# Gated linear attention stage: raw weights in buffers of their own, patches ahead of text, one norm for the first tile and the second batch, and another order of the bank keeps

## The edit

The raw weights get buffers of their own: the first two lie in memory that later holds decay sums and their exponentials, the others share the second batch's values, so that four pieces need no wait. The loads of the last two pieces and of the third and fourth batch's text move behind the store of the decay rows and the first loads of the sums, and their rounding and subtraction into the first unit. The embedding's weights are loaded by SyncE behind the patches, and VectorE turns to the patches ahead of the text. The first tile of the first batch and the whole second batch go through their logarithm, power and shift in succession. The second batch's tiles, its gate logits, and the second unit's query and gate projections are done ahead of the first unit (AHEAD). In every unit VectorE keeps the banks of `extra1` before the differences of the next unit, and in the last batch the first query projection moves into `extra1`. The diff is cut; the views of the raw buffers change in the same way everywhere.

```diff
     def extra1(u):
         s, p = divmod(u, PAIRS)
         if s + 1 == B:
-            return []
+            return projections(u + 1, KIND[2:3])
         if p == 0:
-            return [("x", t) for t in range((s + 1) * NCH, (s + 2) * NCH)]
+            return [("x", t) for t in range((s + 1) * NCH, (s + 2) * NCH)] if s > 0 else []
         if p == 1:
             return [("zt", s + 1)]
...
     def extra3(u):
         s, p = divmod(u, PAIRS)
-        return [("z", s + 1, n) for n in "AB"] if p == 0 and s + 1 < B else []
+        return [("z", s + 1, n) for n in "AB"] if p == 0 and 0 < s < B - 1 else []
 
     def projections(u, kinds):
         return [("proj", u, k, n) for k in kinds for n in "AB"] if u < U else []
 
-    PJ = [("patch", 0), ("patch", 1), ("x", 1), ("x", 2), ("emb", 0), ("x", 3), ("x", 4), ("emb", 1)]
-    PJ += [("V", 0, c) for c in range(1, NCH)] + [("z", 0, "A")] + [("proj", 0, k, "A") for k in KIND]
-    PJ += [("x", 0), ("z", 0, "B"), ("zt", 0), ("V", 0, 0)] + [("proj", 0, k, "B") for k in KIND[0:2]] + [("tri", 0)]
-    PJ += [("proj", 0, k, "B") for k in KIND[2:]] + [("rt", 0)]
+    def key_projections(u):
+        return projections(u + 1, KIND[0:2])
+
+    def query_projections(u):
+        if u == 0:
+            return []
+        return projections(u + 1, KIND[3:] if u // PAIRS + 1 == B else KIND[2:])
+
+    AHEAD = [("x", t) for t in range(NCH, 2 * NCH)] + projections(1, KIND[2:]) + [("z", 1, n) for n in "AB"]
+    PJ = [("patch", 0), ("patch", 1), ("emb", 0), ("emb", 1), ("x", 1), ("x", 2), ("x", 3), ("x", 4)]
+    PJ += [("V", 0, c) for c in range(1, NCH)] + [("z", 0, "A")] + [("proj", 0, k, "A") for k in KIND[0:2]]
+    PJ += [("x", 0), ("proj", 0, "q0", "A"), ("z", 0, "B"), ("proj", 0, "q1", "A"), ("zt", 0), ("proj", 0, "g", "A"), ("V", 0, 0)]
+    PJ += [("proj", 0, k, "B") for k in KIND[0:3]] + [("tri", 0), ("proj", 0, "q1", "B"), ("rt", 0), ("proj", 0, "g", "B")]
+    START = list(PJ) + AHEAD
+    PJ = list(START)
     for u in range(U):
-        PJ += extra1(u) + projections(u + 1, KIND[0:2]) + extra2(u) + projections(u + 1, KIND[2:]) + extra3(u)
+        PJ += extra1(u) + key_projections(u) + extra2(u) + query_projections(u) + extra3(u)
...
-        raw = [value[1][:].rearrange("p c n -> p (c n)")[:, s * KC * WIDE:(s + 1) * KC * WIDE] for s in two]
...
+        wide, spare = KC * WIDE, value[1][:].rearrange("p c n -> p (c n)")
+        raw = [held[:, 2 * SP:2 * SP + KC * HEADS * DV], held[:, 4 * SP:4 * SP + wide]]
+        raw += [spare[:, 0:wide], spare[:, wide:2 * wide], spare[:, 0:wide], spare[:, wide:wide + PAIRS * D]]
...
-                    if n >= 2:
+                    if n >= 4:
...
+                    if u == 1:
+                        sp.wait_ge(w_split, 1)
...
                 for t in two:
                     sp.dma_start(img[:, t], d["patches"][t * TP:(t + 1) * TP]).then_inc(img_loaded[t], 16)
+                sp.dma_start(w_patch, d["L0_tok_W"].rearrange("(k p) n -> p k n", p=P)).then_inc(w_patch_loaded, 16)
                 load_text(0)
                 load_raw(0)
                 load_raw(1)
                 load_text(1)
                 load_raw(2)
-                load_raw(3)
                 for t in two:
                     sp.wait_ge(emb_ready, t + 1)
                     for n in two:
                         sp.dma_start(m.rows[1:1 + NPATCH, (t * TB + n) * NCH], emb[n * NPATCH:(n + 1) * NPATCH, t]).then_inc(emb_placed, 16)
-                load_text(2)
-                load_text(3)
-                load_raw(4)
-                load_raw(5)
+                load_raw(3)
                 for u in range(U):
                     if u % PAIRS == 0:
                         store_rows(u // PAIRS)
                     load_sums(u)
+                    if u == 0:
+                        load_raw(4)
+                        load_raw(5)
+                    if u == 1:
+                        load_text(2)
+                        load_text(3)
...
-                for n in range(SPLITS):
+                def low_part(n):
+
                     pool.wait_ge(w_rounded, n + 1)
...
+                for n in range(4):
+                    low_part(n)
...
                                             ALU.mult).then_inc(query_dec_ready, 1)
+                    if u == 0:
+                        for n in range(4, SPLITS):
+                            low_part(n)
...
-                act.dma_start(w_patch, d["L0_tok_W"].rearrange("(k p) n -> p k n", p=P)).then_inc(w_patch_loaded, 16)
...
                     act.wait_ge(sums_loaded[u % 2], 16 * (u // 2 + 1))
+                    if u == 0:
+                        act.wait_ge(w_split, 2)
...
-                log_of_variance(0)
                 act.wait_ge(tlog_ready, 1)
                 nc.scalar.activation(trstd[:], trstd[:], ACT.Exp, scale=-0.5).then_inc(trstd_ready, 1)
+                log_of_variance(0)
                 power_of_variance(0)
                 for t in range(1, 4):
                     normalise(t)
                 round_weights(0)
-                for t in range(1, 3):
-                    round_x(t)
-                normalise(4)
-                round_weights(1)
-                for t in range(3, 5):
-                    round_x(t)
                 act.wait_ge(evar_ready, 1)
                 nc.scalar.activation(erstd[:], emv[:, :, 1], ACT.Ln, bias=m.eps[0:TP]).then_inc(elog_ready, 1)
                 act.wait_ge(elog_ready, 1)
                 nc.scalar.activation(erstd[:], erstd[:], ACT.Exp, scale=-0.5).then_inc(erstd_ready, 1)
+                round_x(1)
+                normalise(4)
+                for t in range(2, 5):
+                    round_x(t)
+                round_weights(1)
+                for n in (1, 2):
+                    log_of_variance(n)
+                for n in (1, 2):
+                    power_of_variance(n)
+                normalise(0)
+                for use in [("z", 0, "A")] + [("proj", 0, k, "A") for k in KIND[0:2]]:
+                    keep(use)
+                round_x(0)
+                keep(("proj", 0, "q0", "A"))
+                keep(("z", 0, "B"))
                 round_weights(2)
-                for use in [("z", 0, "A")] + [("proj", 0, k, "A") for k in KIND]:
-                    keep(use)
-                log_of_variance(1)
-                power_of_variance(1)
-                normalise(0)
-                round_x(0)
-                keep(("z", 0, "B"))
                 decay_logs(0)
-                for k in KIND:
+                keep(("proj", 0, "g", "A"))
+                for k in KIND[0:3]:
                     keep(("proj", 0, k, "B"))
-                keep(("rt", 0))
-                log_of_variance(2)
-                power_of_variance(2)
                 for t in range(NCH, NCH + NY):
                     normalise(t)
+                keep(("rt", 0))
+                keep(("proj", 0, "g", "B"))
+                for use in AHEAD:
+                    keep(use)
+                    if use[0] == "x" and use[1] + NY < 2 * NCH:
+                        normalise(use[1] + NY)
                 round_weights(3)
                 exponentials(0)
-                for n in range(4, SPLITS):
-                    round_weights(n)
...
-                    for use in projections(u + 1, KIND[0:2]):
+                    for use in key_projections(u):
                         keep(use)
                     if u + 1 < U:
                         exponentials(u + 1)
-                    for use in extra2(u) + projections(u + 1, KIND[2:]):
+                    for use in extra2(u) + query_projections(u):
...
                     for use in extra3(u):
                         keep(use)
+                    if u == 0:
+                        for n in range(4, SPLITS):
+                            round_weights(n)
...
+                counted = [0]
+
+                def take_statistics(tiles):
                     for t in tiles:
+                        counted[0] += 1
                         nc.vector.bn_stats(stats[:, t], m.rows[:, t]).then_inc(stats_ready, 1)
-                    dve.wait_ge(stats_ready, sum(len(range(TILES)[g]) for g in GROUPS[0:n + 1]))
-                    for t in tiles:
+
+                def aggregate(n):
+                    dve.wait_ge(stats_ready, counted[0])
+                    for t in range(TILES)[GROUPS[n]]:
                         last = nc.vector.bn_aggr(mv[:, t], stats[:, t])
                     last.then_inc(var_ready, 1)
+
+                def statistics(n):
+                    take_statistics(range(TILES)[GROUPS[n]])
+                    aggregate(n)
...
-                dve.wait_ge(txt_loaded[0], 48)
-                statistics(0, GROUPS[0])
...
-                shifts(0)
...
                     wait_taken(dve, ("patch", t))
                     nc.vector.tensor_tensor(xt[:, t], xg, spread(b1[:], 2, TP), ALU.add).then_inc(xt_ready, 1)
+                dve.wait_ge(txt_loaded[0], 48)
+                statistics(0)
...
```

(97 more changed lines are left out.)

## What the kernel has to compute

```python
h = tok(x, ...)      # layernorm of 72 + 72 patch rows of 768, times W, layernorm, + position; a class row ahead
h = concatenate([h, txt], axis=1)                 # 4 batches of 1 + 36 + 512 rows, 256 wide
h = h + gla(layernorm(h), Wq, Wk, Wv, Wo, Wg, bg, Wog)
...
q, k, v = x @ Wq, x @ Wk * DK ** -0.5, x @ Wv     # 8 heads, DK = 128, DV = 64
alpha = sigmoid((x @ Wg + bg) / 16)
state = alpha * state + k[:, None] * v[None, :]   # for each token in turn
out = einsum('bhk,bhkv->bhv', q, state)
return (out * sigmoid(x @ Wog)) @ Wo
```

## The kernel as it stood

| what | value |
|---|---|
| time, median of three runs | 964.61 us (962.74 to 964.98) |
| profiled execution: its own time, its span | 961.95 us, 960.2 us |
| busy in the span | PE 748.6, DVE 556.6, ACT 420.4, POOL 303.7 us |
| PE busy in 0 to 20, 20 to 40, 40 to 60 us | 0.00, 15.79, 10.83 us |
| PE busy in 60 to 80, 80 to 100, 100 to 120 us | 9.73, 0.00, 17.01 us |
| PE busy in 120 to 160, 160 to 200, 200 to 240, 240 to 280 us | 38.11, 31.83, 38.13, 31.83 us |
| PE busy in 280 to 320, 320 to 360, 360 to 400 us | 39.40, 35.62, 36.50 us |

### Its profile

One profiled execution on the slowest core, in us unless ns is written; L12 is line 12 of the kernel. 1 busy time (PEld: TensorE's weight loads), 2 busy tenths in 40 slices (PEclk: granted clock), 3 DMA queues, 4 the chain that ended last, 5 costly groups with the idle time before them and its releaser, 6 DMA issues. The chain is left out here.

```text
span 960.2 us, 15351 instructions
## 1 busy us (share of the span) xinstructions
PE 748.6 (78%) x5434; PEld 678.2 (71%) x5434; DVE 556.6 (58%) x1330; ACT 420.4 (44%) x793; POOL 303.7 (32%) x230
## 2 busy tenths in 40 slices
PE   0860799799979989974616999999159994899997
PEld 0650688698869889963615999999148883688884
DVE  2521464545544464534085999997177862477775
ACT  1453343534344333416504566665237761533330
POOL 2303211111111121113205888885487210411010
PEclk9985799899989999976556999999679998699999
DMA  5223101111110110007701322221422103400000
GB/s 150 70 70 93 25 20 30 24 25 29 44 24 2 49 24 25 1 2 226 263 0 45 88 89 89 85 84 58 135 61 62 44 24 87 143 17 28 17 17 18
DMA packets 50949, 57.38 MB, mean 60 GB/s; under 512 B 11491, under 2 KB 41283, under 8 KB 50747
## 3 DMA queue, kind: packets, MB, share of 16 engines
q1 hardware_dynamic: 42935, 44.24, 15.9%
q0 software_dynamic: 4960, 11.07, 4.3%
q10 hardware_dynamic: 2980, 1.10, 0.5%
HBM read 42.86 MB, written 13.38 MB: 59 GB/s over the span
## 5 line engine op out<-in xcount | busy, mean ns | idle before, releaser
L73 PE MATMUL front_pj<-front_x_hi,front_w_lo 128*128 128x330 f32 (+1 forms) x320 | 99.3, 310 | 12.5 <-DVE front_value L631 10.7
L74 PE MATMUL front_pj<-front_x_lo,front_w_hi 128*128 128x330 f32 (+1 forms) x320 | 95.9, 300 | 0.0
L75 PE MATMUL front_pj<-front_x_hi,front_w_hi 128*128 128x330 f32 (+1 forms) x320 | 95.7, 299 | 0.0
L1274 POOL DMA_INDIRECT ffn_arena<-y_dram,ffn_gate_source x50 | 67.5, 1351 | 42.9 <-DVE ffn_gate_source L1172 31.2
L411 POOL TENSOR_TENSOR front_scratch<-front_query_t,h 128x1100 f32<-128x1100 f32 x16 | 40.5, 2530 | 108.8 <-PE front_att L940 108.8
L73 PEld LDWEIGHTS front_pj<-front_x_hi,front_w_lo 128*128 128x128 f32 x320 | 62.6, 196 | 16.1 <-DVE front_value L631 12.6
L1282 POOL TENSOR_TENSOR ffn_w_lo<-ffn_raw,ffn_w_hi 128x1024 fp32r<-128x1024 f32 x25 | 59.9, 2397 | 25.4 <-ACT ffn_w_hi L1345 13.2
L2257 DVE SCALAR_TENSOR_TENSOR ffn_acc<-ffn_ob,ffn_gate_cw,ffn_acc 128x256 f32<-128x256 f32 (+1 forms) x126 | 60.9, 483 | 12.0 <-PE ffn_ob L75 8.3
L403 POOL TENSOR_TENSOR front_value_dec<-front_value,front_scratch 110x512 f32<-110x512 f32 x16 | 17.0, 1061 | 150.7 <-PE front_ts L924 123.2
L74 PEld LDWEIGHTS front_pj<-front_x_lo,front_w_hi 128*128 128x128 f32 x320 | 62.3, 195 | 0.2
L75 PEld LDWEIGHTS front_pj<-front_x_hi,front_w_hi 128*128 128x128 f32 x320 | 62.3, 195 | 0.0
(11 more groups left out here) (322 smaller groups left out, 2252.5 us busy)
## 6 DMA issues: line engine op xcount, KB each, us to landing
h<-decay_rows_dram SPq DMA_DIRECT2D x16, 550.0 KB, 4.9
ffn_raw<-in_L_ffn_W SPq DMA_DIRECT2D x16, 512.0 KB, 8.0
places_dram<-ffn_arena SPq DMA_DIRECT2D x25, 256.0 KB
y_dram<-ffn_arena SPq DMA_DIRECT2D x4, 550.0 KB
y_dram<-rows SPq DMA_DIRECT2D x4, 550.0 KB
ffn_raw<-in_L_ffn_expert_w SPq DMA_DIRECT2D x8, 256.0 KB, 5.4
ffn_h_rows<-y_dram SPq DMA_DIRECT2D x5, 384.0 KB, 7.2
out<-ffn_out SPq DMA_DIRECT2D x14, 128.0 KB
```

Source lines behind the costliest of these rows:

```text
L73: nc.tensor.matmul(out, w_lo, x_hi, start=first, stop=False)
L74: nc.tensor.matmul(out, w_hi, x_lo, start=False, stop=False)
L75: return nc.tensor.matmul(out, w_hi, x_hi, start=False, stop=last)
L1274: nc.gpsimd.indirect_dma_start(out=xg[i % NX][:, o], out_offset=None, in_=m.y_dram, in_offset=bass.IndirectOffsetOnAxis(ap=router.source[: ...
```

## Forecast, written ahead of the run

The prediction saw no throughput bound at the gated stage's start, only a chain of waits, with PE nearly full from 112 us on. Its terms, 9.5 + 12 + 6 + 4 + 4 = 35.5 us, gave 929 us, range 915 to 944.

## Timing with the edit

Run time went down by 4.8%.

The changed kernel takes 917.25 us (median of four runs, 915.4 to 923.46), against 964.35 us before (also four runs, the three of the table ahead among them): a ratio of 0.9521, with a 95% interval of 0.9492 to 0.9549. That is 47.1 us less.

What follows compares the result with a forecast made beforehand.

Steps and rivals of the forecast that it cites:

- the chain of waits at the start: Start of the gated stage: PE stands still for 30.12 us before 102.99, in waits across four engines and a queue.
- The four terms of the start: Claimed gains before and in the first units: store 9.5, splits and differences 12, patches 6, work done ahead 4 us.
- Term one: Decay rows' store, held in SyncE's queue by a weight load until 76.90: later raw loads behind it save about 9.5 us.
- Term two: After the first unit's probabilities: tiles turned in advance and GpSimd's splits behind the first unit save about 12 us.
- Term three: Patch normalisation no longer waits for the text: up to 10 us earlier, counted as 6 us.
- Term four: Second unit's projections fill the remaining gap while the sums travel: 4 of some 8 us, since attention then waits for states.
- Term five: Freeing banks before the differences and earlier projections of the last batch: 4 us.
- The rival: VectorE's early keeps wait for PE in nine units, 4.65 us each, 42 us: about 971 us; chance of slower 0.04.

## Looking back

### Why the prediction was right, and where its sum was off

The kernel took 917.25 us; 929 us was predicted, with 915 to 944 us as the range. The direction and the chain of waits at the start were right. The sum was 35.5 us and 47.1 us came. The four terms of the start come to 31.5 us, and the traces have 28.6 us there; the fifth was put at 4 us, less than a quarter of what it measured, and that is the whole shortfall. How the 28.6 us divide among the four terms is shown only in part, so that their sum came out so near may be partly luck.

**The main cause.** TensorE waits less in two places. At the start of the stage the chain of waits across the engines is shorter: the traces of the two kernels are 28.6 us apart at the end of the second unit. After that VectorE frees the projection banks ahead of the next unit's differences, which shortens eight units by 14.4 us in all, and in the last batch a query projection fills a wait, 4.6 us in three units. Together that is the 47.6 us by which the changed kernel leads at the end of the last unit but one.

No single edit brought this. With VectorE's keeps put back behind the differences, the changed kernel took 929.21 us, 12.0 us more, and TensorE again waited 7.9 us behind kept values and 10.5 us behind tiles, as in the kernel before. With SyncE's store of the decay rows put ahead of the last weight loads, and nothing else changed, the kernel before went from 964.65 to 954.74 us, 9.9 us less. The patches ahead of the text are worth 6.4 us, and the query projection in the last batch 6.4 us by the times and 4.6 us by the units.

**Term one, the store (9.5 us predicted, 9.9 measured).** SyncE issues transfers in the order of its program, so a weight load that waited for its buffer held a store whose data ScalarE began to write at 67.15 us, until 76.90 us. With the store moved ahead, the first differences started 9.4 us earlier, and 9.9 us came off the time.

**Term two, splits and differences (12 us predicted, 2.1 measured for the splits alone).** The prediction saw rightly that GpSimd's last two weight splits stood ahead of the second differences, and these ahead of the tiles. With the splits behind the first unit TensorE went on 7.5 us earlier. But the splits didn't vanish: they took 5.3 us on GpSimd in the second unit, ahead of its value scaling, and 2.1 us were left of the gain, measured on the kernel before with the store already first. The step that failed is that time won in a first unit was counted as won at the end. In the changed kernel the third load of the sums, which SyncE issues behind two batches of text, holds the same place: VectorE waits there until 95.62 us, and GpSimd's splits would have held it until 92.8 us without that load. That unit gives back 6.8 us: the low part of the mix, a unit's last step on VectorE, ends at 86.11 and 110.88 us in the first two units, and ended at 121.49 and 139.51 us before, so that the lead falls from 35.4 to 28.6 us.

**Term three, the patches (6 us predicted, 6.4 measured).** The decay rows came 11.1 us earlier. With the text put first again 7.7 us of that went, and 6.4 us of the time. The other 3.4 us belong to the rest of the new start, the common norm and the order of the keeps, which wasn't tried alone.

**Term four, work done ahead (4 us predicted, 2.8 measured, not separated from nothing).** The second unit's projections and the second batch's tiles, a stretch of 9.4 us on TensorE, were put into a wait for the sums. Without them the kernel took 920.05 us: TensorE then idled 11.54 us in that wait, but not the 5.9 us later ahead of the first attention, and the second unit ended 1.5 us later. The prediction was right that most of this work only changes the wait it stands in.

**Term five, banks and last batch (4 us predicted, 12.0 and 6.4 measured).** This is the mis-sized term. The prediction took TensorE to be nearly full from 112 us on, and priced this term as a remainder and not by the units. But in the kernel before TensorE was busy only 31.83 of 40 us from 160 to 200 us and again from 240 to 280 us, and in each of these stretches it waited 5.2 us for the banks of the tiles. Each differences pass takes 2.53 us of VectorE, and the keeping of the banks that TensorE needs next stood behind it. Units with projections of the next batch's values became 1.55 and 1.63 us shorter, units with the next batch's tiles 3.08 and 1.80 us. Six units carry values and two, after the first, carry tiles: 14.4 us over the eight in the traces. Of that 11.9 us stand at the stage's last add, because in the changed kernel's trace the last unit and the adds behind it took 2.8 us longer than with the keeps put back. TensorE's granted clock was 0.65 in that last unit against 0.77, both means of the levels of 1.2 and 2.4 GHz; in the unit before it the clock was 1.00 in both, with TensorE busy 14.9 of 15.1 us. The last batch's units went from 16.63 to 15.10 us because a projection that needs nothing of the unit fills the wait for the probabilities.

**The rival, that VectorE would wait for TensorE in nine units and lose up to 42 us,** did not come: no unit became longer by it, and the unit that carries neither values nor tiles takes 17.99 us with either order. The differences are needed only in the next unit and had slack; the banks had none.

**What stays open.** The parts as measured add up to 9.9 + 2.1 + 6.4 + 12.0 + 2.8 + 6.4 = 39.6 of 47.1 us. Two were measured on the kernel before and four on the changed one, so they needn't add up. The traces tell where the rest lies. After the second unit the 14.4 and 4.6 us are the whole growth of the lead, so the rest lies in the start: of the 28.6 us at the end of the second unit, the store brings 8.4, the patches 7.7, the splits 1.7 and the work done ahead 1.5 us, which leaves 9.4 us. That the tiles of the second batch no longer stand behind the second differences, which the prediction had counted in term two, and the common norm are the likeliest holders of these; that is argued, not shown.

### What to carry to other kernels

When an engine that limits a stage takes its banks from another engine's list, put what frees banks ahead of what the next iteration only needs later, and price it by the iteration: here 1.5 to 3.1 us each in eight units, more at the end than the store's 9.9 us. A stage that is 80% busy is not full: 31.83 of 40 us left room for this gain. In an in-order queue of transfers, a store that starts the next chain goes ahead of loads that wait for a buffer. Work that is moved out of one wait is not gone: look where it lands, since here 7.5 us won in the first unit were 2.1 us at the end.

### What the runs showed of the hardware

VectorE's ten differences take 2.53 us when GpSimd is idle and 4.65 us when they start behind GpSimd's query scaling, which runs from 97.81 for 2.50 us in the kernel before: the difference, 2.12 us, is nearly the whole of what remained of GpSimd's instruction. The same 4.65 us came in three other kernels, each time behind that instruction, and 3.71 us where GpSimd had 1.39 us left to run when the pass began. The Trainium skill, on its page "SBUF — State Buffer", section "SBUF: two separate sides", says that VectorE and GpSimd share one pair of ports, that whichever starts first holds it for its whole instruction, and that a VectorE operation with two inputs from SBUF is then fully blocked by a GpSimd operation that reads there. The rows agree: in the kernel before, the first of the ten operations took 2.46 us, until 0.1 us after GpSimd's end, and the others took about 0.32 us each, as with GpSimd idle.

The normalisation of the two patch tiles took 3.75 us at 10.24 us, beside two GpSimd instructions, of 2.33 us from 10.24 and 1.04 us from 12.53. It took 1.26 us at 22.71 us in the kernel before, where GpSimd ran nothing. So its start came 12.5 us earlier and its end 10.0 us. Little of the 2.5 us lost can have reached the embedded rows, since VectorE soon after waited 2.64 us for the text, until 19.44 us; that is read from the rows and was not tried.
